# One order of GpSimd's low-part subtractions for rounds 1 and 2 of a two-layer mixer kernel

## The chip, the cores and the metric

The kernel runs on 1 core of one Trainium2 chip. The metric is the device time of one execution in microseconds (us), as the median of several runs. "PE" is TensorE, "DVE" VectorE, "ACT" ScalarE, "POOL" GpSimd and "SP" SyncE.

## The reference, cut to what matters

Two layers are computed on x of shape (64, 32, 512), each with a residual:

```python
x = x + L0_ffn(L0_cond(x, cond_128, ...))   # per-sample 32x32 mixing of channels; then base weight + top-2 of 8 low-rank experts
x = x + L1_ffn(L1_cond(x, cond_128, ...))   # grouped convolution with 9 taps along the 512 axis + context; then top-2 of 4 low-rank experts
```

The second layer is what the change touches. Its convolution and its projection to the experts' 64 middle values and 4 router logits are both linear, so the kernel projects first (with shifted copies of the weights) and applies the 9 taps to the 68 projected columns afterwards.

## The kernel before, in words

The 2048 rows (64 samples of 32 channels) are cut in 4 groups of 512 columns (TOK), a group in 4 tiles of 128 (t = 0 to 3), the 512 features in 4 chunks of 128 (c = 0 to 3). The numbers of a group: layer 0 makes x1 from it, layer 1 makes the output from x1.

Matmuls run on a 32-bit format (fp32r) that keeps only part of the mantissa. So every operand is split in two tiles: ACT copies the value into the high part (`zh`, `xTh`, `x1Th`, `xsh`), and POOL or DVE subtracts that from the value to get the low part (`zl`, `xTl`, `x1Tl`, `xsl`). Three matmuls (high x high, high x low, low x high; lines 1097 to 1099, helper `hi_lo`) stand for one full one.

Each engine has its own program, an order written out by hand; engines meet in semaphores alone, and each engine runs its list strictly in order. The rounds i = 1, 2, 3 of each list work on three groups at a time: p = i - 1 in layer 1, i in layer 0, and n = i + 1 at the start of layer 0. Rounds 1 and 2 on PE are:

- `make_y(i)`: layer 0 of group i.
- `project(p, t)` for the four tiles: the products S, U, V of group p, in a ring of PSUM banks.
- `x_first(n, 0)`, `x_first(n, 1)`: first products of group n.
- `taps(p)` (L1251): 9 taps x 3 matmuls. The 5 even taps wait for `ze_lo` of all four tiles of group p, the 4 odd taps for `zo_lo` of all four (L1254).
- `x_first(n, 2)`, `x_first(n, 3)`, `x_base(n, 0)`.
- `turn_mw(p)` (L1259, transposes at L1262), which waits for `mw_ok` from DVE's `route1(p)`; then `mix_logits(n, t)` (L1127), the rest of `x_base`, `experts1`, `turn_lw`.

ACT, rounds 1 and 2: `x_high(n, c)` for four chunks, then for each tile t: `s_out(p, t)`, `z_high(p, t)` (L542, an even and an odd half of tile t), `x1_high(i, t)` (L560); then `mix_place(3)` in round 1, the copies `sums_high(i, n)`, `gate_exp`, `bias_high` and others.

DVE, rounds 1 and 2: `z_full(p, t)` for four tiles (L857, L866 and L869: adds S to U and to V, from PSUM, into `outb`). `outb` has two slots for z, so `z_full(p, t)` for t of 2 and 3 waits until `z_low(p, t - 2)` has read its slot. In round 1 the steps of `mix_late` (L805, an instruction with both inputs in SBUF) and `mix_late_sum` (L811) stand between them. Then come `sums(i, n)` and `sums_low(i, n)` for four tiles (L918 and L786, eight instructions of 128x256 with both inputs in SBUF), then `route1(p)` (L872 on: waits for the end of `taps(p)`, adds the context, ranks the experts, writes `mw`, L890), then `bias_low`, `mwT_low`, `logits`, `route0` and the outputs.

POOL's helpers: `x_low(g, c)` (L368; 128x512, recorded at L371), `z_low(p, t)` (L374; an even part of 128x340 at L376, which posts `ze_lo`, and an odd part of 128x272 at L380, which posts `zo_lo`), `x1_low(i, n)` (L384; 128x512, recorded at L387), `context(g)` (L363; 128x272, recorded at L364) and `bias_rows(g)` (L353; recorded at L359). `x1_low(i, ·)` is first needed by PE's `project(i, ·)`, one round later. `x_low(n, c)` is needed chunk by chunk by `x_first(n, ·)`.

Of the kernel before, what the change touches and what calls it, by code (L numbers as in the profile page):

```python
# [12 lines left out]
G = 4  # L13
TG = 4
C = 32
BT = P // C
D = 512
DC = D // P
# [26 lines left out]
def two_layer_mixer(nc: bass.Bass, xT, early, wrep, lgw, wT, wrow, lbT, az, tapw, b1T, side, out):  # L45
    with ExitStack() as ctx:
# [3 lines left out]
        def sem(name):  # L50
            return ctx.enter_context(nc.semaphore(name))
# [108 lines left out]
        def x_parts(g):  # L160
            return (xTh, xTl) if g else (x1Th, x1Tl)
# [53 lines left out]
        def lg_cols(t):  # L215
# [12 lines left out]
        attb_mm, attl_ok, attT_mm, attT_ok, prod_ok, agg_ok, mix_ok, mixb_mm, mixb_ok, obc_ok, obc_hi, obc_lo = (  # L228
            sem(n) for n in ("attb_mm", "attl_ok", "attT_mm", "attT_ok", "prod_ok", "agg_ok", "mix_ok",
                             "mixb_mm", "mixb_ok", "obc_ok", "obc_hi", "obc_lo"))  # L230
# [3 lines left out]
        lgt_ok, lgsum_mm, lgsum_ok, azt_ok, wsum_ok, brow_mm, xb_ok, ctx_mm, ctx_ok, pjsum_mm, pjsum_ok, pj_ctx_ok = (  # L234
            sem(n) for n in ("lgt_ok", "lgsum_mm", "lgsum_ok", "azt_ok", "wsum_ok", "brow_mm", "xb_ok", "ctx_mm", "ctx_ok",
                             "pjsum_mm", "pjsum_ok", "pj_ctx_ok"))
# [37 lines left out]
        def x1_part(i, n):  # L274
            hi, lo = x1_parts(i)
            if i < G - 1:
                return x1T[:, i % 2, :, cols(n)], hi[:, :, cols(n)], lo[:, :, cols(n)]
            return x1T[:, i % 2, n, :], hi[:, n, :], lo[:, n, :]
# [59 lines left out]
        def _(pool):  # L338
# [14 lines left out]
            def bias_rows(g):  # L353
                if g == 1:
                    pool.wait_ge(obc_lo, 1)
                elif g:
                    pool.wait_ge(xs_lo, TG * g)
                b0 = g * TG * BT
                nc.gpsimd.tensor_tensor(obc, attT[:, b0:b0 + TG * BT].unsqueeze(2).to_broadcast([K0, TG * BT, C]),  # L359
                                        early_s[0:K0, A_MB:A_MB + C].unsqueeze(1).to_broadcast([K0, TG * BT, C]),  # L360
                                        ALU.mult).then_inc(obc_ok, 1)

            def context(g):  # L363
                nc.gpsimd.tensor_tensor(pj_ctx[:, :, :], pj_sum[:, :].unsqueeze(1).to_broadcast([P, TG, PJ]),  # L364
                                        ctxbias[:, TG * g:TG * (g + 1)].unsqueeze(2).to_broadcast([P, TG, PJ]),
                                        ALU.mult).then_inc(pj_ctx_ok, 1)

            def x_low(g, c):  # L368
                pool.wait_ge(x_hi, DC * g + c + 1)
                hi, lo = x_parts(g)  # L370
                nc.gpsimd.tensor_tensor(lo[:, c, :], xT_s[:, g % 2, c, :], hi[:, c, :].bitcast(F32),  # L371
                                        ALU.subtract).then_inc(x_lo, 1)

            def z_low(p, t):  # L374
                pool.wait_ge(ze_hi, TG * p + t + 1)
                nc.gpsimd.tensor_tensor(zl[:, t, 0:QE, :].rearrange("p k e -> p (k e)"), zf[:, t % 2, 0:NE],  # L376
                                        zh[:, t, 0:QE, :].bitcast(F32).rearrange("p k e -> p (k e)"),
                                        ALU.subtract).then_inc(ze_lo, 1)
                pool.wait_ge(zo_hi, TG * p + t + 1)
                nc.gpsimd.tensor_tensor(zl[:, t, QE:TAPS, :].rearrange("p k e -> p (k e)"), zf[:, t % 2, NE:NE + NO],  # L380
                                        zh[:, t, QE:TAPS, :].bitcast(F32).rearrange("p k e -> p (k e)"),
                                        ALU.subtract).then_inc(zo_lo, 1)

            def x1_low(i, n):  # L384
                pool.wait_ge(x1_hi, TG * i + n + 1)
                full, hi, lo = x1_part(i, n)
                nc.gpsimd.tensor_tensor(lo, full, hi.bitcast(F32), ALU.subtract).then_inc(x1_lo, 1)  # L387
# [65 lines left out]
                sums_low(t)  # L453
            for i in range(1, G):
                p, n = i - 1, i + 1
                if i == 1:
                    x_low(n, 0)
                    x_low(n, 1)
                    z_low(p, 0)
                    x_low(n, 2)  # L460
                    z_low(p, 1)
                    x_low(n, 3)
                    z_low(p, 2)
                    z_low(p, 3)
                    pool.wait_ge(ctx_ok, 1)
                    pool.wait_ge(pjsum_ok, 1)
                    pool.wait_ge(mix_ok, BT * (G - 1))
                    context(0)
                    x1_low(i, 0)
                    x1_low(i, 1)  # L470
                    x1_low(i, 2)
                    x1_low(i, 3)
                    bias_rows(n)
                elif n < G:
                    for c in range(DC):
                        x_low(n, c)
                    z_low(p, 0)
                    x1_low(i, 0)
                    z_low(p, 1)
                    x1_low(i, 1)  # L480
                    z_low(p, 2)
                    z_low(p, 3)
                    x1_low(i, 2)
                    x1_low(i, 3)
                    bias_rows(n)
                else:
                    for c in range(DC):
                        x1_low(i, c)
                    for t in range(TG):
                        z_low(p, t)  # L490
                if i < G - 1:
                    pool.wait_ge(pj_ok, i)
                    context(i)
# [1018 lines left out]
```

## Time and profile before

| | us |
|---|---|
| median of 3 runs | 179.64 |
| lowest and highest of them | 177.53 and 180.08 |
| the profiled execution, its own time | 180.08 |
| its span, first to last instruction | 178.4 |

How to read it: the span is what the rows cover; 1.68 us of the profiled execution lie around it (180.08 - 178.4). All starts in rows are us from the start of the span. Busy is the time an engine spends in instructions that do work; waiting for semaphores isn't busy. In the timeline a row is an instruction or a run of like ones (x4), with its start, the time it took (for a run, from the first start to the last end), and the idle time before it with what ended it.

### The profile page before, as it was taken

Reading aid. Unit: us, or ns where it says so; the run is one execution under the profiler, and the core shown is the slowest. Engines: PE = TensorE matmul, PEld = TensorE weight load, DVE = VectorE, ACT = ScalarE, POOL = GpSimd, SP = SyncE. Lnnn points to the kernel's source line nnn. Section 1 sums busy time; section 2 is a strip of 40 time slices with the busy share of each in tenths; the row PEclk is TensorE's granted clock in tenths of the full one; section 3 lists DMA queues with packets and bytes.
Section 4 is the critical chain, followed back from the end, with each engine's and each line's share of the span. In section 5 each row is a group of like instructions: output and inputs, shape, how many; then the busy total and the mean of one; then the engine's idle time right before and its main releaser. Section 6 shows DMA issues by size and latency. Waiting matters only on the chain.

```text
span 178.4 us, 3105 instructions
## 1 busy us (share of the span) xinstructions
PE 170.2 (95%) x1098; PEld 159.5 (89%) x1098; DVE 125.5 (70%) x259; ACT 87.2 (49%) x204; POOL 93.5 (52%) x98
## 2 busy tenths in 40 slices
PE   7999999999999999994999999999999999999990
PEld 7878889999899999993989999999899999999980
DVE  1579199689954559998997435988997963377660
ACT  3864659795454467505134176423224464236231
POOL 8220507999199899981008299930006786056000
PEclk9999999999999999999999999999999999999998
DMA  5899400524002400000033000000041000000336
GB/s 172 230 335 395 189 0 0 191 78 160 5 0 78 163 0 0 4 0 0 0 117 124 0 0 0 4 0 2 0 176 62 0 0 4 2 0 0 121 118 235
DMA packets 7215, 13.21 MB, mean 74 GB/s; under 512 B 800, under 2 KB 1696, under 8 KB 7200
## 3 DMA queue, kind: packets, MB, share of 16 engines
q1 hardware_dynamic: 6768, 12.62, 20.6%
q10 hardware_dynamic: 432, 0.39, 0.7%
q8 instruction: 9, 0.15, 0.4%
q14 instruction: 6, 0.05, 0.1%
HBM read 8.82 MB, written 4.19 MB: 73 GB/s over the span
## 4 chain that ended last, share of the span: by engine, by line
PE 89%; DVE 5%; ACT 2%; issue 1%; POOL 0%; ACTq 0%; DVEq 0%; POOLq 0%
PE ps L1097 20%; PE ps L1099 20%; PE ps L1098 20%; PE ps L1189 8%; PE ps L1090 3%; PE ps L1110 3%; PE ps L1127 2%; DVE xsl L786 2%; PE ps L1286 2%; PE ps L1287 2%; DVE xs L918 1%; PE ps L1170 1%; PE ps L1298 1%; PE ps L1201 1%; PE ps L1328 1%
## 5 line engine op out<-in xcount | busy, mean ns | idle before, releaser
L1097 PE MATMUL ps<-xw_h,xTh 128*128 128x264 f32 (+1 forms) x96 | 30.6, 319 | 0.0
L371 POOL TENSOR_TENSOR xTl<-xT_s,xTh 128x512 fp32r<-128x512 f32 x12 | 15.7, 1334 | 27.2 <-ACT xTh L511 21.8
L1098 PE MATMUL ps<-xw_l,xTh 128*128 128x264 f32 (+1 forms) x96 | 29.9, 311 | 0.0
L1099 PE MATMUL ps<-xw_h,xTl 128*128 128x264 f32 (+1 forms) x96 | 29.8, 311 | 0.0
L376 POOL TENSOR_TENSOR zl<-outb,zh 128x340 fp32r<-128x340 f32 x15 | 15.2, 1010 | 14.8 <-ACT zh L546 7.9
L1097 PEld LDWEIGHTS ps<-xw_h,xTh 128*128 128x128 f32 x96 | 18.1, 188 | 0.3 <-issue 0.2
L866 DVE TENSOR_TENSOR outb<-ps,s_sb 128x340 f32<-128x340 f32 x16 | 8.2, 510 | 14.5 <-PE ps L1099 10.8
L1098 PEld LDWEIGHTS ps<-xw_l,xTh 128*128 128x128 f32 x96 | 18.1, 188 | 0.1
L1099 PEld LDWEIGHTS ps<-xw_h,xTl 128*128 128x128 f32 x96 | 18.1, 188 | 0.0
L1189 PEld LDWEIGHTS ps<-mixT,xp 128*128 128x128 f32 x128 | 16.8, 191 | 1.3
L853 DVE SCALAR_TENSOR_TENSOR x1T<-ps,side_s,xT_s 128x512 f32<-128x512 f32 x16 | 12.0, 749 | 7.6 <-PE ps L1099 7.3
L1189 PE MATMUL ps<-mixT,xp 128*128 128x128 f32 x128 | 17.0, 276 | 0.0
L387 POOL TENSOR_TENSOR x1Tl<-x1T,x1Th 128x512 fp32r<-128x512 f32 x12 | 16.4, 1379 | 0.0
L546 ACT ACTIVATE zh<-outb 128x340 fp32r<-128x340 f32 x16 | 7.8, 489 | 17.1 <-DVE outb L866 12.4
L387 POOL TENSOR_TENSOR xTl<-x1T,xTh 128x512 fp32r<-128x512 f32 x4 | 6.0, 1500 | 16.5 <-ACT xTh L569 16.5
L847 DVE SCALAR_TENSOR_TENSOR xT_s<-ps,sum_w,xT_s 128x512 f32<-128x512 f32 x16 | 11.6, 743 | 1.6 <-PE ps L1201 1.5
L380 POOL TENSOR_TENSOR zl<-outb,zh 128x272 fp32r<-128x272 f32 x15 | 12.0, 799 | 0.0
L554 ACT ACTIVATE ex<-dif 128x32 f32<-128x32 f32 (+1 forms) x8 | 1.8, 223 | 18.4 <-DVE dif L769 18.4
L534 ACT ACTIVATE xp<-ps 128x384 f32<-128x384 f32 x12 | 5.8, 488 | 9.7 <-PE ps L1099 9.6
L574 ACT ACTIVATE xsh<-xs 128x256 fp32r<-128x256 f32 x12 | 5.0, 417 | 11.0 <-DVE xs L918 6.6
L540 ACT ACTIVATE s_sb<-ps 128x340 f32<-128x340 f32 x16 | 7.1, 442 | 6.6 <-PE ps L1099 6.5
L869 DVE TENSOR_TENSOR outb<-ps,s_sb 128x272 f32<-128x272 f32 x16 | 7.0, 439 | 2.1 <-PE ps L1099 1.9
(232 smaller groups left out, 519.5 us busy)
## 6 DMA issues: line engine op xcount, KB each, us to landing
xT_s<-in_xT_dram SPq DMA_DIRECT2D x16, 256.0 KB, 4.2
out_dram<-outb SPq DMA_DIRECT2D x12, 256.0 KB, 2.3
x1T<-in_wT_dram SPq DMA_DIRECT2D x4, 256.0 KB, 7.0
outb<-in_wrow_dram SPq DMA_DIRECT2D x4, 256.0 KB, 7.5
x1T<-in_az_dram SPq DMA_DIRECT2D x1, 680.0 KB, 8.5
outb<-in_tapw_dram SPq DMA_DIRECT2D x1, 576.0 KB, 3.7
out_dram<-x1T SPq DMA_DIRECT2D x2, 256.0 KB, 2.3
lgw_s<-in_lgw_dram SPq DMA_DIRECT2D x1, 272.0 KB, 3.4
```

The lines of the kernel that those rows point to most:

```text
L371: nc.gpsimd.tensor_tensor(lo[:, c, :], xT_s[:, g % 2, c, :], hi[:, c, :].bitcast(F32), ALU.subtract).then_inc(x_lo, 1)
L376: nc.gpsimd.tensor_tensor(zl[:, t, 0:QE, :].rearrange("p k e -> p (k e)"), zf[:, t % 2, 0:NE], zh[:, t, 0:QE, :].bitcast(F32).rearrange("p ...
L380: nc.gpsimd.tensor_tensor(zl[:, t, QE:TAPS, :].rearrange("p k e -> p (k e)"), zf[:, t % 2, NE:NE + NO], zh[:, t, QE:TAPS, :].bitcast(F32). ...
L387: nc.gpsimd.tensor_tensor(lo, full, hi.bitcast(F32), ALU.subtract).then_inc(x1_lo, 1)
L546: nc.scalar.activation(zh[:, t, 0:QE, :].rearrange("p k e -> p (k e)"), zf[:, t % 2, 0:NE], ACT.Copy).then_inc(ze_hi, 1)
L847: nc.vector.scalar_tensor_tensor(out=xT_s[:, i % 2, c, :], in0=ps[:, BROW[i], :], scalar=sum_w[:, c:c + 1], in1=xT_s[:, i % 2, c, :], op0= ...
L853: nc.vector.scalar_tensor_tensor(out=x1T[:, i % 2, c, :], in0=ps[:, Y[c], :], scalar=side_s[:, S_BB + c:S_BB + c + 1], in1=xT_s[:, i % 2, ...
L866: nc.vector.tensor_tensor(zf[:, t % 2, 0:NE], ps[:, ring(t, "U"), 0:NE], s_sb[:, t % 2, :], ALU.add).then_inc(ze_ok, 1)
L1097: nc.tensor.matmul(dst, sh, mh, start=start and c == 0, stop=False)
L1098: nc.tensor.matmul(dst, sh, ml, start=False, stop=False)
L1099: last = nc.tensor.matmul(dst, sl, mh, start=False, stop=stop and c == n - 1)
L1189: nc.tensor.matmul(ps[:, Y[c], cols(t)], p0[:, t, cols(c)], mixer(i, t), start=t == 0, stop=False)
```

## The change

In rounds 1 and 2 POOL's list gets one order. Before, round 1 did `z_low` of tiles 1, 2 and 3 between and right behind the `x_low` of group 2, ahead of all `x1_low`; round 2 did all four `x_low` first and then alternated, with both `z_low(p, 2)` and `z_low(p, 3)` ahead of `x1_low(i, 2)`. After, both rounds do `x_low` 0 and 1, `z_low(p, 0)`, `x_low` 2 and 3, and then `x1_low(i, t)` for t = 0 to 3 with `z_low(p, t)` ahead of it for t = 1, 2, 3. The waits and `context(0)` of round 1 stand ahead of `x1_low(1, 2)`. Round 3 and every other engine's list stay.

```diff
             for i in range(1, G):
                 p, n = i - 1, i + 1
-                if i == 1:
+                if n < G:
                     x_low(n, 0)
                     x_low(n, 1)
                     z_low(p, 0)
                     x_low(n, 2)
-                    z_low(p, 1)
                     x_low(n, 3)
-                    z_low(p, 2)
-                    z_low(p, 3)
-                    pool.wait_ge(ctx_ok, 1)
-                    pool.wait_ge(pjsum_ok, 1)
-                    pool.wait_ge(mix_ok, BT * (G - 1))
-                    context(0)
-                    x1_low(i, 0)
-                    x1_low(i, 1)
-                    x1_low(i, 2)
-                    x1_low(i, 3)
-                    bias_rows(n)
-                elif n < G:
-                    for c in range(DC):
-                        x_low(n, c)
-                    z_low(p, 0)
-                    x1_low(i, 0)
-                    z_low(p, 1)
-                    x1_low(i, 1)
-                    z_low(p, 2)
-                    z_low(p, 3)
-                    x1_low(i, 2)
-                    x1_low(i, 3)
+                    for t in range(TG):
+                        if t:
+                            z_low(p, t)
+                        if i == 1 and t == 2:
+                            pool.wait_ge(ctx_ok, 1)
+                            pool.wait_ge(pjsum_ok, 1)
+                            pool.wait_ge(mix_ok, BT * (G - 1))
+                            context(0)
+                        x1_low(i, t)
                     bias_rows(n)
                 else:
                     for c in range(DC):
```

## Rows read from the trace of the kernel before

**Rows 1.** The page, busy us (share of the span) of each engine.

```profile
PE 170.2 (95%) x1098; PEld 159.5 (89%) x1098; DVE 125.5 (70%) x259; ACT 87.2 (49%) x204; POOL 93.5 (52%) x98
```

**Rows 2.** Waits of PE: who waited for whom, us in total, times, longest.

```profile
PE ps L1262 <- DVE late L890: 2.4, 1, 2.4
```

**Rows 3.** Timeline of POOL, round 1: start, us, engine, line, operation.

```profile
61.99 1.36 POOL L376 TENSOR_TENSOR zl<-outb,zh 128x340 fp32r<-128x340 f32 x1 [0.69 <-ACT zh L546]
...
68.16 1.37 POOL L376 TENSOR_TENSOR zl<-outb,zh 128x340 fp32r<-128x340 f32 x1
...
71.09 0.96 POOL L380 TENSOR_TENSOR zl<-outb,zh 128x272 fp32r<-128x272 f32 x1
72.01 0.82 POOL L364 TENSOR_TENSOR late<-pj_sum,ctxbias 128x272 f32<-128x272 f32 x1
72.80 5.76 POOL L387 TENSOR_TENSOR x1Tl<-x1T,x1Th 128x512 fp32r<-128x512 f32 x4
```

**Rows 4.** Timeline of PE, round 1.

```profile
72.05 0.29 PE L1097 MATMUL ps<-zh,tap_h 128*128 128x272 f32 x1
...
83.00 0.44 PE L1262 MATMUL ps<-ident,late 128*128 128x128 f32 x2 [2.38 <-DVE late L890]
```

**Rows 5.** Timeline of DVE, rounds 1 and 2.

```profile
68.67 0.50 DVE L866 TENSOR_TENSOR outb<-ps,s_sb 128x340 f32<-128x340 f32 x1
...
70.40 1.93 DVE L918 TENSOR_TENSOR xs<-x1T 128x256 f32<-128x256 f32 x2
...
79.10 0.43 DVE L877 TENSOR_TENSOR late<-ps,late 128x272 f32<-128x272 f32 x1
...
82.52 0.42 DVE L890 TENSOR_TENSOR late<-late,w 128x256 f32<-128x256 f32 x1
...
116.08 0.42 DVE L918 TENSOR_TENSOR xs<-x1T 128x256 f32<-128x256 f32 x1
```

**Rows 6.** Timeline of ACT, round 1.

```profile
62.34 0.61 ACT L569 ACTIVATE x1Th<-x1T 128x512 fp32r<-128x512 f32 x1
```

**Rows 7.** Timeline of POOL, round 2.

```profile
94.23 5.02 POOL L371 TENSOR_TENSOR xTl<-xT_s,xTh 128x512 fp32r<-128x512 f32 x4 [13.33 <-ACT xTh L511]
102.98 0.92 POOL L376 TENSOR_TENSOR zl<-outb,zh 128x340 fp32r<-128x340 f32 x1 [3.73 <-ACT zh L546]
...
104.58 1.30 POOL L387 TENSOR_TENSOR x1Tl<-x1T,x1Th 128x512 fp32r<-128x512 f32 x1
105.83 0.94 POOL L376 TENSOR_TENSOR zl<-outb,zh 128x340 fp32r<-128x340 f32 x1
...
110.79 1.13 POOL L376 TENSOR_TENSOR zl<-outb,zh 128x340 fp32r<-128x340 f32 x1 [0.43 <-ACT zh L546]
...
112.80 2.89 POOL L387 TENSOR_TENSOR x1Tl<-x1T,x1Th 128x512 fp32r<-128x512 f32 x2
```

**Rows 8.** Timeline of PE, round 2.

```profile
113.08 0.29 PE L1097 MATMUL ps<-zh,tap_h 128*128 128x272 f32 x1
...
116.35 0.29 PE L1099 MATMUL ps<-zh,tap_l 128*128 128x272 f32 x1
...
121.49 0.38 PE L1262 MATMUL ps<-ident,late 128*128 128x128 f32 x2
```

**Rows 9.** Windows: busy of each engine; granted TensorE clock third from the end.

```profile
80.46:83.00 2.54, 0.16 (x2) 0.01 (x1) 2.27 (x10) 1.64 (x5) 0.43 (x1) 1.00 0.00 0
173.90:177.00 3.10, 0.00 (x0) 0.00 (x0) 0.33 (x2) 0.75 (x2) 0.00 (x0) 1.00 0.97 338
177.00:178.40 1.40, 0.00 (x0) 0.00 (x0) 0.00 (x0) 0.00 (x0) 0.00 (x0) 0.64 0.00 1
10.34:13.60 3.26, 3.26 (x10) 2.72 (x11) 2.96 (x4) 2.68 (x6) 0.90 (x1) 1.00 1.01 327
```

**Rows 10.** Chain that ended last: start, us until the next; 512-column matmuls.

```profile
12.55 0.43 PE ps L1097
...
20.56 0.23 PE ps L1097
```

## Prediction

> **What bounds the kernel now.** I read the page first, then PE's waits, then the timelines of POOL, PE and DVE side by side for rounds 1 and 2. PE is busy 95% of the span [rows 1]: nearly every microsecond PE loses lengthens the run, and nearly every microsecond another engine loses is free until PE meets it. Once it is under way PE waits only once for any length, 2.4 us in round 1, where the transposes of `turn_mw(0)` wait for the last step of `route1(0)` on DVE [rows 2]. In round 2 the same stretch loses nothing: the first tap starts at 113.08 and the transposes at 121.49, with no idle time between, 8.41 us apart [rows 8]. That is what PE needs from its first tap to `turn_mw`. In round 1 the first tap starts at 72.05 and the transposes at 83.00 [rows 4], where 72.05 + 8.41 = 80.46 would have done: 2.54 us lost.
>
> The second thing to see is how close POOL is. In round 1 the last `z_low` ends at 72.05 (71.09 + 0.96) [rows 3], and PE's first tap starts at 72.05 [rows 4]. The even taps need only the even parts, finished by the start of the odd one at 71.09, so the taps are not held, with about 1 us to spare. In round 2 the last even part ends at 111.92 (110.79 + 1.13) [rows 7], 1.16 us ahead of the first tap [rows 8]. So what the change moves, the place of `z_low(p, 3)` in POOL's list, has about 1 us of cover in each round. Everything else it moves has a round or more: `x1_low(i, ·)` is read by `project(i, ·)` one round on.
>
> **Round 1, step by step.** No instruction is added or removed. POOL runs the same 15 instructions from 61.99 to 78.56 (72.80 + 5.76) without a gap [rows 3]. The last tile's even part had its odd part, the context and four `x1_low` behind it; now it has only the odd part and one `x1_low` behind it. I count back from the end of the list: 78.56 less one `x1_low` (5.76 / 4 = 1.44) less one odd part (0.92 from start to start, 72.01 - 71.09) gives 76.2 [rows 3]. Going forward gives the same. From start to start an undisturbed pair of even and odd part takes 1.60 (0.87 + 0.73), an `x1_low` 1.25, an `x_low` 1.255 (5.02 / 4) [rows 7]; the context takes 0.79, and the even part takes 0.45 more where it meets DVE's 128x512 instruction, which two do [rows 3]. So: 61.99 + 2.05 + 2.51 + 1.25 = 67.8; `z_low(0, 1)` 2.05 to 69.9; `x1_low` to 71.1; `z_low(0, 2)` 1.8 to 72.9; context 73.7; `x1_low` 1.44 to 75.2; last even part 1.09 to 76.2. Nothing makes the new order wait: the first `x1_high` ends at 62.95 [rows 6], four microseconds ahead of its `x1_low`; the semaphores of the context come from work that was over before round 1.
>
> A semaphore takes 0.06 us (82.94 on DVE to 83.00 on PE) [rows 4, 5], so the first tap starts at 76.3 and not at 72.05: PE stands for 4.2 us. The odd parts are ready 0.9 us later, ahead of the odd taps. What is late next is `turn_mw(0)`: 76.3 + 8.41 = 84.7 against 83.00, if DVE is ready. `route1(0)` took 3.84 us from 79.10 to 82.94 [rows 5]. It now starts when the taps end, 3.4 us behind their start (116.35 + 0.12 - 113.08) [rows 8], at 79.7, and is over at 83.6: the old wait is covered by 1.1 us, so it disappears into the new one. I also check DVE's own lateness. `z_full(0, 3)` reuses the slot that `z_low(0, 1)` reads. That `z_low` now ends at about 69.9, so `z_full(0, 3)` starts 1.2 us later than at 68.67 [rows 5]; the eight `sums` instructions start at 71.7 and not at 70.40. But they are paced by POOL, not by their start (below), and POOL's list ends where it did. With three of them left then, at 0.4 to 0.5 each, they end by 79.9. `route1` is over by 83.8 at the latest figure, still ahead of 84.7. Round 1 costs 84.7 - 83.0 = **+1.7 us**.
>
> **Round 2.** Times here are on the old clock; all engines are shifted alike by round 1. POOL idled 3.73 us ahead of the first `z_low` of this round, waiting for ACT [rows 7]; the old order had all four `x_low` ahead of that wait. The new one puts two of them behind it: 2 x 1.255 (5.02 / 4) = 2.5 us moved from idle time into the tight stretch. Also one more `x1_low` stands ahead of `z_low(1, 3)`. Forward from 102.98: first `z_low` to 104.58, two `x_low` to 107.1, `x1_low` to 108.35, `z_low` 1.60 to 109.95, `x1_low` to 111.2, then at the disturbed durations `z_low` 2.0 (1.09 + 0.92), `x1_low` 1.44 and the last even part 1.09 (1.13 less the overlap of two rows, 0.04) [rows 3, 7]: 115.7. The first tap starts at 115.7 and not at 113.08: **+2.6 us**, with no old wait to be set against it [rows 7, 8]. DVE then has `route1(1)` over 3.4 + 3.84 = 7.2 us after the first tap, under 8.41: not late.
>
> The first two `x_first(3, ·)` are 24 matmuls ahead of the first tap at 113.08, at the taps' spacing of 0.12 us from 110.2 on [rows 8], and they read chunk 2 a little later; the moved `x_low` are over at 107.1, 3 us ahead. Nothing is lost there. Without that cover it would cost what is missing, one for one.
>
> **How the contention is bounded.** What the trace doesn't show is how POOL and DVE meet in the new order. An addition of 128x256 on DVE takes 0.42 when POOL rests (116.08) and two took 1.93 at 70.40 while POOL ran [rows 5]; POOL's `x1_low` takes 1.44 from start to start under it, 1.25 without [rows 3, 7]. So one meeting costs POOL about 0.19 us, and some 0.45 where DVE's 128x512 instruction is met (even part 1.37 against 0.92 undisturbed) [rows 3, 7]. Ends: if no DVE instruction disturbed POOL, the last even part would be done at 74.5 in round 1 and 114.9 in round 2, +0.0 and +1.9, in sum +1.9 us. If every one of some seven meetings a round cost the whole 0.42, it would be 7 x 0.23 = 1.6 more a round, in sum +7.5 (4.3 + 3.2). I take 0.19, which is measured on the same pair of instructions.
>
> The rows show the two engines taking turns, not running slower together: under POOL's four `x1_low` DVE finished about one instruction for each. The Trainium skill (SBUF — State Buffer, "Who interferes with whom") says that a DVE instruction with two SBUF inputs and a GpSimd one that reads SBUF exclude each other for the whole instruction. By that rule a meeting costs POOL the whole DVE instruction if DVE gets in first, which is the upper end above; by the row it costs 0.19. The measured turn is taken.
>
> **Sum.** 1.7 + 2.6 = +4.3 us. Against the profiled execution, 180.08 + 4.3 = 184.4; round 3 and what lies around the span keep their length. That execution is 0.44 above the median, so on the median it is 179.64 + 4.3 = **183.9 us**, 2.4% slower. A measurement of this kernel tells about 2% (3.6 us) from no change.
>
> **Rivals.**
> - *The clock falls in the new stall.* TensorE's granted clock stayed at 1.00 through the old idle stretch of 2.54 us and through 3.10 us after the last matmul, and was lower (mean 0.64) in the 1.4 us after that [rows 9]. The new stall of 4.2 us is longer than either stretch that passed unharmed. Price: at the start 512 columns took 0.43 us, the 1.2 GHz level by the spacing (the granted column reads 1.00 there), and later 0.23 [rows 10]; PE had then been busy without a break for 3.26 us (10.34 to 13.60) [rows 9]. That long at the lower level costs half of it, +1.6, for a total of 185.5. The Trainium skill (TensorE: Matmul & The Clock Gate, "Why this matters for your kernels") warns of idle gaps between bursts of matmuls; by it the clock would fall. Against: the rows show no drop inside the kernel, and 4.2 is not much over 3.10. Chance 0.22.
> - *POOL is hardly disturbed and the taps wait less.* The +1.9 above, 181.5: not slower by what can be measured. It decides from a last even part done by about 75.9 in round 1 and 115.3 in round 2 together. For it: in round 1 the DVE instructions arrive 1.3 us later, and some may meet nothing. Against: DVE has eight to place and POOL runs without a gap. Chance 0.15.
> - *The old stall goes and the taps aren't held (faster).* Short `z_low` parts among the long `x1_low` would give DVE its turns sooner, `sums` would end sooner and `route1(0)` with them; were the taps on time, up to 2.54 us are saved: 177.1. It needs the last even part by 74.5 in round 1 and 113 in round 2. Even undisturbed POOL has it at 74.5 and 114.9. Chance 0.02.
> - *Every meeting costs in full*, and DVE becomes late for `turn_mw` on top: from the 187.1 that the +7.5 gives, up. Chance 0.06.
>
> **Chances.** My forecast, +4.3, has the rest, 0.55, and about a fifth of that lies under 3.6. So slower by over 2%: 0.11 short of 0.55, plus 0.22 and 0.06, 0.72. Within 2%: 0.11 + 0.15, 0.26. Faster: 0.02. The range runs from the undisturbed sum, 181.5, to 187.1 (both the fallen clock and half of the dearer meetings, 179.64 + 4.3 + 1.6 + 1.6 = 187.1).
>
> **What the new profile would show.** PE's waits: two entries at the first tap, about 4.2 and 2.6 us, put down to POOL's even parts (L376 before the change), and the entry at the transposes gone. POOL's timeline: in round 1 the list still ends near 78.6; in round 2 two `x_low` behind the first `z_low`. `z_full(0, 3)` waits for POOL. Granted clock 1.00 throughout if the first rival is wrong. I'd be wrong if the taps start before 75 in round 1, if PE still waits at `turn_mw`, or if PE loses time anywhere in round 3.

## The result and the profile after

| | us |
|---|---|
| changed kernel, median of 6 runs | 185.8 (184.8 to 190.02) |
| kernel before, median of 6 runs beside it | 179.44 (177.41 to 180.12) |
| ratio | 1.0389, 95% interval 1.0318 to 1.0459 |
| the profiled execution, own time and span | 184.94 and 183.2 |

The change makes the kernel slower. The ratio compares the executions in the fast state alone, 3.9% or 7.0 us on 179.44, while the medians of all six lie 6.4 us apart. The forecast was 183.9 with a range of 181.5 to 187.1. Line numbers behind the changed list are 14 smaller than before: `hi_lo` is L1083 to L1085, the transposes of `turn_mw` are L1248.

PE's waits come first (total, times, longest):

```profile
PE ps L1083 <- POOL zl L376: 6.7, 2, 4.1
PE ps L1076 <- POOL ones_r L341: 1.2, 1, 1.2
```

The wait at the transposes [rows 2] is gone, and two waits for an even part of `z_low` stand in its place. POOL's timeline of round 1, to be held beside [rows 3], shows where they come from:

```profile
59.43 1.36 POOL L376 TENSOR_TENSOR zl<-outb,zh 128x340 fp32r<-128x340 f32 x1 [0.70 <-ACT zh L532]
60.76 0.76 POOL L380 TENSOR_TENSOR zl<-outb,zh 128x272 fp32r<-128x272 f32 x1
61.49 2.54 POOL L371 TENSOR_TENSOR xTl<-xT_s,xTh 128x512 fp32r<-128x512 f32 x2
...
71.14 1.44 POOL L387 TENSOR_TENSOR x1Tl<-x1T,x1Th 128x512 fp32r<-128x512 f32 x1
72.54 1.08 POOL L376 TENSOR_TENSOR zl<-outb,zh 128x340 fp32r<-128x340 f32 x1
73.59 0.94 POOL L380 TENSOR_TENSOR zl<-outb,zh 128x272 fp32r<-128x272 f32 x1
74.49 1.46 POOL L387 TENSOR_TENSOR x1Tl<-x1T,x1Th 128x512 fp32r<-128x512 f32 x1
```

The last even part ends at 73.62 (72.54 + 1.08), 14.19 us behind the start of the round's first `z_low`; the forecast had 14.2 (76.2 - 61.99). In round 2, beside [rows 7], two `x_low` now stand behind the first `z_low`, and the last even part ends at 116.24, 12.69 us behind the first one's start; the forecast had 12.7 (115.7 - 102.98):

```profile
103.55 0.92 POOL L376 TENSOR_TENSOR zl<-outb,zh 128x340 fp32r<-128x340 f32 x1 [6.21 <-ACT zh L532]
104.42 0.78 POOL L380 TENSOR_TENSOR zl<-outb,zh 128x272 fp32r<-128x272 f32 x1
105.15 2.55 POOL L371 TENSOR_TENSOR xTl<-xT_s,xTh 128x512 fp32r<-128x512 f32 x2
...
115.16 1.08 POOL L376 TENSOR_TENSOR zl<-outb,zh 128x340 fp32r<-128x340 f32 x1
```

PE's timeline of both rounds, beside [rows 4, 8]:

```profile
73.77 0.56 PE L1083 MATMUL ps<-zh,tap_h 128*128 128x272 f32 x1 [4.12 <-POOL zl L376]
74.13 0.43 PE L1084 MATMUL ps<-zl,tap_h 128*128 128x272 f32 x1
74.36 0.43 PE L1085 MATMUL ps<-zh,tap_l 128*128 128x272 f32 x1
...
77.09 0.29 PE L1083 MATMUL ps<-zh,tap_h 128*128 128x272 f32 x1
77.22 0.29 PE L1084 MATMUL ps<-zl,tap_h 128*128 128x272 f32 x1
...
83.61 0.38 PE L1248 MATMUL ps<-ident,late 128*128 128x128 f32 x2
...
116.39 0.37 PE L1083 MATMUL ps<-zh,tap_h 128*128 128x272 f32 x1 [2.58 <-POOL zl L376]
...
126.41 0.38 PE L1248 MATMUL ps<-ident,late 128*128 128x128 f32 x2
```

Two things are to be seen. `turn_mw` waits for nothing in either round. And the taps behind the wait are 0.23 apart (74.36 - 74.13), where later ones are 0.13 apart (77.22 - 77.09). From the first tap to the transposes PE needs 9.84 us in round 1 (83.61 - 73.77) and 10.02 in round 2 (126.41 - 116.39), not 8.41 [rows 8]. The windows say why (the granted clock is third from the end):

```profile
69.49:73.77 4.28, 0.16 (x3) 0.03 (x1) 3.83 (x5) 2.68 (x9) 4.28 (x6) 0.96 0.00 0
73.77:76.80 3.03, 3.03 (x13) 3.03 (x14) 2.69 (x4) 0.42 (x1) 2.33 (x3) 0.50 0.00 0
76.80:83.61 6.81, 6.81 (x52) 6.79 (x51) 3.75 (x13) 1.40 (x4) 1.53 (x2) 1.00 0.01 2
113.59:116.20 2.61, 0.22 (x2) 0.01 (x1) 2.51 (x3) 0.99 (x4) 2.61 (x3) 1.00 0.00 0
117.90:121.30 3.40, 3.40 (x17) 3.40 (x17) 1.29 (x2) 0.00 (x0) 1.71 (x2) 0.52 0.00 0
121.30:126.41 5.11, 5.11 (x39) 5.07 (x39) 3.75 (x13) 1.40 (x4) 0.64 (x1) 1.00 0.01 2
```

In round 1 PE stands for 4.28 us, counted from where the next matmul would have been due (69.49) to the first tap (73.77). The clock falls to 0.50 (the 1.2 GHz level) just ahead of the restart, and 3 us of taps run at half speed. In round 2 the same count gives 2.74 us, from 113.65 (the last matmul at 113.53 and 0.12 for it) to 116.39; the window shown lies inside it. The clock falls behind this one too, 1.5 us after PE has restarted. The Trainium skill (TensorE: Matmul & The Clock Gate, "Why this matters for your kernels") warns of idle gaps between bursts of matmuls; the trace agrees at the gap of 4.28 us. The gap of 2.74 us is shorter than those that the section warns of, and there the measurement decides.

The account of the two profiled executions closes to 0.2 us. From the first `z_low` of round 1 to the end of the span it is 116.4 us before (178.4 - 61.99) and 123.8 after (183.2 - 59.43), 7.4 more. The waits make 1.74 in round 1 (4.28 less the old 2.54) and 2.74 in round 2, the clock 1.43 (9.84 - 8.41) and 1.61 (10.02 - 8.41): 7.5. This stretch, from the first `z_low` to the end, leaves out what happens at the start of the kernel, so it is used again below for single profiles. The account sets the changed kernel against an execution of the kernel before whose clock did not fall; the experiments show that in most of them it does fall.

### The profile page after: what moved, and what is told of

Read it like the earlier page. It is cut to its first block, busy times and chain, and to the rows that moved or that the text cites. A ratio compares the mean times of both kernels' runs of the same rounds, so it can differ in the third digit from the quotient of the medians.

```text
span 183.2 us, 3105 instructions
## 1 busy us (share of the span) xinstructions
PE 170.4 (93%) x1098; PEld 159.7 (87%) x1098; DVE 123.8 (68%) x259; ACT 87.1 (48%) x204; POOL 94.9 (52%) x98
## 4 chain that ended last, share of the span: by engine, by line
PE 78%; POOL 15%; ACT 2%; DVE 2%; issue 1%; ACTq 0%; DVEq 0%; POOLq 0%
PE ps L1083 18%; PE ps L1085 18%; PE ps L1084 18%; PE ps L1175 8%; POOL zl L376 5%; POOL x1Tl L387 4%; POOL xTl L371 3%; POOL zl L380 3%; PE ps L1113 2%; PE ps L1076 2%; PE ps L1096 2%; PE ps L1272 2%; PE ps L1273 2%; PE ps L1156 1%; PE ps L1284 1%; PE ps L1187 1%
## 5 line engine op out<-in xcount | busy, mean ns | idle before, releaser
L1083 PE MATMUL ps<-xw_h,xTh 128*128 128x264 f32 (+1 forms) x96 | 30.6, 318 | 0.0
L1085 PE MATMUL ps<-xw_h,xTl 128*128 128x264 f32 (+1 forms) x96 | 29.8, 311 | 0.0
L1083 PEld LDWEIGHTS ps<-xw_h,xTh 128*128 128x128 f32 x96 | 18.1, 188 | 0.3 <-issue 0.2
L1085 PEld LDWEIGHTS ps<-xw_h,xTl 128*128 128x128 f32 x96 | 18.1, 188 | 0.0
L532 ACT ACTIVATE zh<-outb 128x340 fp32r<-128x340 f32 x16 | 7.8, 489 | 18.9 <-DVE outb L852 14.2
L1083 PE MATMUL ps<-zh,tap_h 128*128 128x272 f32 x27 | 9.4, 347 | 6.7 <-POOL zl L376 6.7
L1083 PEld LDWEIGHTS ps<-zh,tap_h 128*128 128x128 f32 x27 | 6.5, 240 | 7.1 <-issue 7.1
```

The lines of the kernel that those rows point to most:

```text
L532: nc.scalar.activation(zh[:, t, 0:QE, :].rearrange("p k e -> p (k e)"), zf[:, t % 2, 0:NE], ACT.Copy).then_inc(ze_hi, 1)
L1083: nc.tensor.matmul(dst, sh, mh, start=start and c == 0, stop=False)
L1085: last = nc.tensor.matmul(dst, sl, mh, start=False, stop=stop and c == n - 1)
```

## Experiments

Each ratio is against the kernel before, run on the same chip.

**The two rounds apart.** `round1_only` has the new list in round 1 and the old one in round 2, `round2_only` the reverse. Against the changed kernel, in short:

```diff
-                if n < G:
+                if i == 1:            # round1_only; i == 2 in round2_only, the old list in the other round
```

> The new order in round 1 alone, round 2 as before. Theory (PE waits for the last even part of z_low, and the clock falls behind each long wait): the first tap of round 1 waits 4.2 to 4.3 us for POOL, the old wait at the transposes of turn_mw(0) is gone, the granted clock is at 0.5 for about 3 us behind the wait; round 2 shows no wait at the taps. Time: +1.7 for the waits and +1.4 for the clock, about +3.1 us on the kernel before. Rival (the two rounds cost only together, because round 1 makes DVE or POOL late for round 2): under +1 us here and a wait left in round 2.

> The new order in round 2 alone, round 1 as before. Theory: the wait of 2.4 us at the transposes of turn_mw(0) stays, the first tap of round 2 waits 2.6 us for POOL, the granted clock falls to 0.5 for about 3.4 us somewhere behind it: +2.6 and +1.6, about +4.2 us. With round1_only this adds up to the whole change, about +7.3. Rival (a wait of 2.6 us is too short for the clock, as the kernel before shows with its 2.5, and the fall in round 2 needs the long wait of round 1 ahead): +2.6 us, clock 1.00.

In the kernels that follow line numbers are up to 3 larger than before; the transposes of `turn_mw` are L1264 in three of them.

Round 1 alone gives 181.96 us, ratio 1.0162 (1.0064 to 1.0259), +2.9 us against 3.1 expected; one wait of 4.1 at the taps, none in round 2. Round 2 alone gives 184.06, ratio 1.0292 (1.021 to 1.0374), +5.2 against 4.2. Its waits and two of its windows:

```profile
PE ps L1099 <- POOL zl L376: 2.6, 1, 2.6
PE ps L1264 <- DVE late L892: 2.4, 1, 2.4
```

```profile
80.00:91.00 11.00, 9.34 (x46) 8.59 (x46) 8.53 (x26) 3.50 (x10) 0.00 (x0) 0.84 0.06 24
...
116.00:126.00 10.00, 9.95 (x63) 9.98 (x64) 6.49 (x17) 1.82 (x5) 3.90 (x4) 0.83 0.01 2
```

The waits are as computed, and the two rounds cost separately: 2.9 + 5.2 = 8.1, with intervals that hold the 7.0 of both. The new thing is the first window. It lies behind the old wait at `turn_mw(0)`, which this kernel keeps, and here the clock fell behind it. In the profile before it hadn't:

```profile
83.00:90.00 7.00, 7.00 (x41) 6.48 (x41) 6.44 (x19) 1.48 (x4) 0.00 (x0) 1.00 0.00 0
```

That is also why round 2 alone costs 1 us more than expected. From the first `z_low` of round 1 to the end of the span `round1_only` takes 119.49 us, 3.1 more than the 116.41 before, and `round2_only` 122.25, 5.8 more: 2.7 for its new wait, 1.6 for the clock behind that, and the rest for the clock behind the old wait.

**The clock by itself.** `after_filled` keeps PE busy while it waits.

```diff
                 pe.wait_ge(xb_ok, DC * (p + 2))
+                if p < G - 2:
+                    keep_busy(PJB, 34 if p == 0 else 20)
```

> The changed kernel, with 34 matmuls of 256 columns on constants in round 1 and 20 in round 2 put on PE behind the wait for xb_ok in taps(p), ahead of the waits for ze_lo; they write the bank that the taps then clear. Theory (some 3 us of the slowdown are the lowered clock): the fillers take 4.0 and 2.3 us of the two waits, the granted clock stays at 1.00 through both rounds, and the kernel is 2.7 to 3.2 us faster than the changed one, about +4.3 on the kernel before. Rival (the lowered clock is hidden behind other engines, or the loss beyond +4.3 lies elsewhere): within 0.7 us of the changed kernel though the clock is 1.00.

It takes 182.51 us, 3.3 less than the changed kernel's 185.8 by the medians and 2.9 by the ratios, 1.0229 (1.0125 to 1.0332) against 1.0389; on the kernel before it is +4.1 us. The clock reads 1.00 through both rounds:

```profile
70.00:75.00 5.00, 4.98 (x41) 4.78 (x41) 4.44 (x6) 2.88 (x10) 5.00 (x6) 1.00 0.01 3
112.00:118.00 6.00, 5.85 (x48) 5.65 (x47) 5.79 (x6) 2.05 (x6) 5.99 (x6) 1.00 0.00 0
```

From the first `z_low` of round 1 to the end it takes 120.88 us, against 123.77 in the changed kernel and 116.41 in the one before. So between these profiles the lowered clock makes 2.9 us and the waits 4.5, and the other engines hide next to nothing of it.

**The clock in the kernel before.** `before_filled` does the same for the old wait.

```diff
                 x_base(n, 0)
+                if n == 2:
+                    pe.wait_ge(lwT_lo, n)
+                    keep_busy(LWT, 18)
                 turn_mw(p)
```

> The kernel before with 18 matmuls of 256 columns on constants put on PE ahead of turn_mw(0), in a bank that is free there: they take 2.1 of the 2.5 us that PE waits, and delay nothing. Theory (the wait of 2.5 us lowers the clock in some executions of the kernel before and not in others; its runs had mean clocks of 0.986 to 0.999): here every run has a mean clock of 0.99 or more, and the median is 0.3 to 1 us below that of the kernel before. Rival (the lower mean clocks come from the end of the kernel or from its start): the clocks spread as before.

All six runs have a mean clock of 0.997 to 1.0; of the 19 runs of the kernel before on that chip 14 had 0.986 to 0.989, and 5 had 0.997 or 0.998. The time is 177.92 against 179.86, ratio 0.9892 (0.9863 to 0.9921): 1.9 us, more than the 0.3 to 1 expected. So an idle stretch of 2.5 us, which passed without harm in the one execution I had read, usually doesn't.

The mean clock does not explain all of the 1.9 us. The 5 runs whose clock held took 179.86 to 180.23 us, no less than the 14 others with 178.86 to 180.43. The profiled execution before is of their kind (0.997, 180.08 us), and it lost time at the start: its first `z_low` came at 61.99, here at 60.13, and from there to the end the two take 116.41 and 116.37, the same. What the fall costs is better read from `round2_z3_last` below. It keeps the old wait and has no other, its clock fell behind it (mean 0.64 from 83 to 87), and the same stretch takes 118.24: 1.8 us more. On other chips the runs of the kernel before with a held clock are of two kinds, 177.4 to 178.0 us and 179.7 to 180.2. That the start is what parts them is likely and not shown, as one of them alone was profiled.

This changes what the 7 us are made of. Against an execution of the kernel before whose clock fell behind the old wait, the changed kernel has one fall more and not two. Three of its eight listed runs have a mean clock of 0.962 to 0.966, against 0.98 in the profiled one, so theirs was low for longer; where isn't known.

**Which part of the new order costs.** In round 2 either only the two `x_low` move behind the first `z_low`, or only `x1_low(2, 2)` moves ahead of `z_low(1, 3)`.

```diff
# round2_xlow_split, round 2
-                    for c in range(DC):
-                        x_low(n, c)
-                    z_low(p, 0)
+                    x_low(n, 0); x_low(n, 1)
+                    z_low(p, 0)
+                    x_low(n, 2); x_low(n, 3)
# round2_z3_last, round 2
-                    z_low(p, 3)
-                    x1_low(i, 2)
+                    x1_low(i, 2)
+                    z_low(p, 3)
```

> Of the change in round 2 only this: x_low 2 and 3 stand behind z_low(1, 0); z_low(1, 3) stays ahead of x1_low(2, 2). Theory (the last even part is late by all POOL work moved ahead of it, less the cover of 1.1 us): it is done at 114.3 in the times of the kernel before, the first tap waits 1.3 us, the clock stays at 1.00: +1.3 us. Rival (the clock falls behind a wait this short too): +2.8 us.

> Of the change in round 2 only this: x1_low(2, 2) stands ahead of z_low(1, 3); all four x_low stay ahead of z_low(1, 0). Theory: the last even part is done at 112.8 in the times of the kernel before, against 111.9 there and a first tap at 113.08; the cover takes it all, no wait at the taps, 0 us. Rival (every part of the change costs its share of the 2.6 us): a wait of 1 us or more, with the split 2.6 in sum.

The split costs 1.3 us, ratio 1.0075 (1.0043 to 1.0106), with a wait of 1.2 at the taps. The granted clock is 1.00 from 113 to 126, so nothing fell behind this one; it fell only behind the old wait (0.77 from 83 to 87), as in most executions before:

```profile
PE ps L1264 <- DVE late L892: 2.4, 1, 2.4
...
PE ps L1099 <- POOL zl L376: 1.2, 1, 1.2
```

The other part costs nothing, ratio 0.9948 (0.9911 to 0.9985), and shows no wait there: its last even part ends at 112.85 and the first tap starts at 113.42.

```profile
110.65 1.32 POOL L387 TENSOR_TENSOR x1Tl<-x1T,x1Th 128x512 fp32r<-128x512 f32 x1
111.90 0.95 POOL L376 TENSOR_TENSOR zl<-outb,zh 128x340 fp32r<-128x340 f32 x1
```

So the parts don't share the loss in proportion. Both draw on one cover of 1.1 us: moving `x1_low` alone stays within it, moving the two `x_low` alone costs what goes beyond it, and together they cost the 2.7 us of the whole change, and the clock on top.

**Where the old wait comes from.** `defer_x1` takes the kernel before and lets POOL rest while DVE makes the sums.

```diff
                     context(0)
+                    bias_rows(n)
                     x1_low(i, 0)
                     x1_low(i, 1)
                     x1_low(i, 2)
                     x1_low(i, 3)
-                    bias_rows(n)
```

> The kernel before with one thing moved in round 1 of POOL's list: the four x1_low(1, t) stand behind bias_rows(2), which waits until DVE's sums_low are done, so POOL rests while DVE runs its eight sums instructions. Theory (the old wait of 2.4 us at turn_mw(0) comes from POOL's x1_low, which hold DVE's instructions with two inputs in SBUF to one per 1.44 us): the eight take under 6 us in place of 8.7, route1(0) starts at 76 to 76.5 and not at 79.1, the wait is gone: 2 to 2.5 us faster. Rival (the sums are paced by the exchange with ACT, or the x1_low that now stand beside route1(0) slow it by as much): the eight take over 7.5 us or route1 over 4.8, and under 1 us is gained.

It got slower: 181.5 us, ratio 1.0123 (1.002 to 1.0226). The sums went as expected, but one instruction of `route1(0)` took all the gain back. DVE's timeline:

```profile
73.96 0.42 DVE L786 TENSOR_TENSOR xsl<-xs,xsh 128x256 fp32r<-128x256 f32 x1
74.53 0.43 DVE L786 TENSOR_TENSOR xsl<-xs,xsh 128x256 fp32r<-128x256 f32 x1 [0.15 <-ACT xsh L574]
75.17 0.44 DVE L877 TENSOR_TENSOR late<-ps,late 128x272 f32<-128x272 f32 x1 [0.21 <-PE ps L1099]
75.64 0.17 DVE L766 TENSOR_REDUCE top<-late 128x4 f32<-128x16 f32 x1
75.73 5.39 DVE L767 TENSOR_TENSOR eq<-late 128x64 f32<-128x64 f32 x1
```

and POOL's:

```profile
75.03 1.05 POOL L359 TENSOR_TENSOR xs<-attT,early_s 8x512 f32<-8x512 f32 x1 [2.67 <-DVE xsl L786]
76.05 4.99 POOL L387 TENSOR_TENSOR x1Tl<-x1T,x1Th 128x512 fp32r<-128x512 f32 x4
81.00 0.63 POOL L364 TENSOR_TENSOR late<-pj_sum,ctxbias 128x272 f32<-128x272 f32 x1
```

The sums are over 5.0 us after their start at 69.92 (8.7 in the profile before), and the route starts at 75.17. Then `eq`, 64 columns with both inputs in SBUF, arrives while POOL is at work and gets no turn until all four `x1_low` are done, at 81.04. PE waits 3.6 us for `route1(0)`, 1.2 more than before. As this might have been chance, the same kernel ran once more:

> defer_x1 once more, for the one instruction of DVE (eq of route1(0)) that took 5.39 us there. Theory (a DVE instruction of two SBUF inputs that arrives while POOL runs instructions without a gap can be passed over until POOL rests): again 4.5 us or more. Rival (it was a chance of one execution, and the turns alternate as in sums): under 2.5 us.

It took 5.39 again. The Trainium skill (SBUF — State Buffer, "Who interferes with whom") has these two kinds of instruction exclude each other; the trace agrees. It shows besides that the turn need not pass to DVE between two of POOL's.

**A better place for x1_low.** In `x1_behind_route` the four wait until DVE has done `route1(0)` and `bias_low(2)`; in `x1_behind_lw` until it has done `route0(2)` too.

```diff
                     context(0)
+                    bias_rows(n)
+                    pool.wait_ge(pj_ok, i)
+                    context(i)
+                    pool.wait_ge(obc_lo, n + 1)     # x1_behind_lw: pool.wait_ge(lw_ok, n + 1)
                     x1_low(i, 0)
                     x1_low(i, 1)
                     x1_low(i, 2)
                     x1_low(i, 3)
-                    bias_rows(n)
...
-                if i < G - 1:
+                if i == 2:
                     pool.wait_ge(pj_ok, i)
                     context(i)
```

> The kernel before with the four x1_low(1, t) of round 1 behind bias_rows(2), context(1) and a wait for obc_lo of group 2, which DVE posts once route1(0) and bias_low(2) are done. POOL then rests through sums and through route1(0). Theory (the old wait is DVE held up by POOL's instructions, in sums by one of 1.44 us at a time and in defer_x1 by all four at once): the eight sums take 5 us as in defer_x1, route1(0) under 3.2, PE has no wait at turn_mw(0), the clock stays at 1.00 in every run. That is 2.5 us for the wait, and up to 1.5 more for the executions of the kernel before whose clock fell: 176 to 177 us, ratio 0.980 to 0.988. Rival (the x1_low beside route0(2) hold up its instructions of two inputs in SBUF, and turn_lw(2) waits in place of turn_mw(0)): a wait of 2 us or more at turn_lw, ratio over 0.993.

> x1_behind_route with the wait for obc_lo replaced by one for lw_ok of group 2, which DVE posts at the end of route0(2). Theory (the wait of 0.8 us at turn_lw(2) in x1_behind_route is DVE's eq and above in route0(2) held up by the x1_low): the wait is gone, POOL has the four x1_low done 7 us or more ahead of z_low(1, 0), and the kernel is 0.5 to 0.9 us faster than x1_behind_route, ratio about 0.978. Rival (something else of DVE's is late for turn_lw, or the x1_low now delay lwT_low and the outputs): no gain, a wait of over 0.5 us stays or moves.

The first takes 176.44 us, ratio 0.9819 (0.9778 to 0.986), as forecast. The sums took 5.0 us and the wait at `turn_mw(0)` is gone. Two details missed: `route1(0)` took 3.7 us and not under 3.2, as its `eq` still waited for POOL's `bias_rows` and `context`, and the mean clocks were 0.993 to 1.0 and not 1.00 in every run; which stretch lowered them is not known. PE's new wait, at the transposes of `turn_lw` (L1173), and its place on DVE:

```profile
PE ps L1173 <- DVE lw L829: 0.8, 1, 0.8
```

```profile
83.87 0.54 DVE L770 TENSOR_TENSOR eq<-xp 128x256 f32<-128x256 f32 x1
84.33 1.51 DVE L771 TENSOR_TENSOR above<-xp 128x256 f32<-128x256 f32 x1
```

The second has no wait of PE left but the one at the start. Its time is 176.17 us, ratio 0.98 (0.9735 to 0.9864). The wait went as expected; that it also runs 0.5 us or more faster than the first isn't shown by the times, as the intervals overlap and the two ran on different chips. One profile of each points that way: from the first `z_low` of round 1 to the end they take 114.69 and 113.68 us. Both beat the kernel before and the changed one.

## Why the prediction was right, and where it was off

- *What bounds the kernel*: right. The time of PE's waits and its lowered clock behind them make the whole difference, and the account closes to 0.2 us.
- *Round 1, +1.7*: 1.74. The first tap waits 4.28 us, 4.2 computed (the semaphore took 0.15 us, from 73.62 to 73.77, and not 0.06); the old wait is covered as forecast. DVE starts its sums later, but they end 17.1 us behind the first `z_low` and not the 17.9 feared, so `route1(0)` had more room than thought.
- *Round 2, +2.6*: 2.74. POOL's list came out to 0.03 us; the rest is the semaphore, 0.15 us here too, which the sum left out. The moved `x_low` alone cost 1.3, the moved `x1_low` alone nothing, both 2.7, as the cover can be used only once.
- *A meeting costs POOL 0.19*: held, the disturbed parts are 1.08 and 0.94 long, against 1.13 and 0.96 before. The upper end, at which every meeting costs the whole instruction of DVE, did not occur. The taking of turns isn't general, as `eq` in `defer_x1` shows; the change itself didn't run into it.
- *The clock*: this is the step that failed. I put it among the rivals at 0.22 and priced it for one wait, +1.6. It fell behind both waits and cost 1.43 and 1.61, so the price for one was right and the number of them wrong. The price was partly luck: it was read from a stretch of unbroken work from 10.34 to 13.60, but PE had worked without a wait since 1.24, so those rows did not show how long the clock would stay low. The reason I gave against it, a clock of 1.00 through the old 2.54 us, was one execution, and in 14 of 19 others the mean clock was lower. So the term was 0 in the forecast and 3.0 between the two profiles; against an execution before whose clock had fallen it is about 1.2 (3.0 less the 1.8 of `round2_z3_last`). The forecast of 183.9 stands between `after_filled` (182.5) and the changed kernel (185.8), and the rival's 185.5 came nearest, in part by luck: it counted one fall of the two, and none in the kernel before. The range held the result only because its upper end had a fallen clock in it.
- *The other rivals*: undisturbed POOL (181.5) didn't occur, a gain didn't either, and DVE was never late for `turn_mw`.

## What to carry to other kernels

When a step moves in a list that an engine runs in order, add up all the work that now stands ahead of each item, and hold it against the slack of its first consumer: nothing is lost inside the slack, and everything beyond it is. Where TensorE is the consumer and the wait is as long as those here (2.5 to 4.3 us), add the slow restart, here 1.4 to 1.8 us for each, and don't trust one execution to show that it won't occur. Look too whether the kernel before already pays it. Work that nobody needs for 20 us, as `x1_low` here, belongs where neither VectorE's two-input instructions nor the bounding engine meet it.

## What the runs showed of the hardware

- Behind the old idle stretch of 2.5 us the granted clock stayed at 1.00 in the profile before and fell in those of `round2_only`, `round2_xlow_split` and `round2_z3_last`; behind the 2.74 us of the changed kernel it fell too. Behind a wait of 1.2 us it stayed at 1.00. The fall may come after the restart (at 117.9, restart at 116.39).
- A VectorE instruction of 64 columns waited 5.3 us for five GpSimd instructions in a row, in both executions that were profiled, though 128x256 ones took turns with the same GpSimd instructions one for one. In `x1_behind_route` the same instruction took 1.03 us, until POOL had nothing more to run. What decides this stays open; no run here varied the form of the instruction alone.
- The clock comes up earlier or later at the start: in the profile before, 512-column matmuls were 0.43 apart until 13.2, in the profile after 0.23 from 9.87 on, and round 1 began 2.6 us sooner. This moves whole executions and is no part of the change; it explains why the profiled spans differ by 4.8 while the stretch from round 1 on differs by 7.4.
